# Causal mask as a matmul, plain row maxima, rows normalised on ScalarE, and another order of transfers in an attention layer

## The edit

In the causal layer the mask is no longer added by VectorE. A second matmul adds it to the diagonal block of each query block's scores, identity (bf16) times a 128 x 128 mask (bf16). VectorE takes plain maxima: one instruction gives three blockwise maxima of the first bank (query block 0, and both key blocks of query block 1), one each handles query blocks 2 and 3, and once in four heads a small instruction joins the blockwise maxima. The last step of the layer norm moves from VectorE to ScalarE, as a scaling with an offset; VectorE and GpSimd compute the offset. In both attention layers SyncE loads the stacks of a group at heads 1, 5, 9 and 13, always behind the maxima of that head, instead of at heads 4, 7, 11 and 15; the waits for the writes to DRAM stand there too.

```diff
     cs = sb("cos_sin", [P, 2, S])
-    mask = sb("causal_mask", [P, S], BF16)
-    junk = sb("junk", [P, NM * S], BF16)
+    mask = sb("causal_mask", [P, P], BF16)
+    ident16 = sb("identity_16", [P, P], BF16)
+    blocks = sb("block_max", [P, H, 3])
+    minus_mean = sb("minus_mean", [P, 4])
+    offset = sb("offset", [P, 4])
...
                         mm = pe.matmul(m_ps[:, m_bank(part), col:col + w], qs[0:MAX_ROW, hm, qb * P:(qb + 1) * P],
-                                       kr, start=True, stop=True)
+                                       kr, start=True, stop=not causal)
+                        if causal:
+                            mm = pe.matmul(m_ps[:, m_bank(part), col + qb * P:col + w], ident16[:], mask[:],
+                                           start=False, stop=True)
                         if last_of_part[qb]:
...
+                if causal and s in (13, 14) and exists(b - 1):
+                    i = s - 13
+                    act.wait_ge(rstd_made, 2 * ((b - 1) * 2 + i + 1))
+                    at(act, stored, (b - 1) * DMA)
+                    for n in (2 * i, 2 * i + 1):
+                        ins = act.activation(yo[:, n, :], hb[:, i, n - 2 * i, :], ACT.Identity,
+                                             bias=offset[:, n:n + 1], scale=rstd[:, n:n + 1])
+                    ins.then_inc(y_normed, 1)
                 if QK_AT <= s < QK_AT + NQ and exists(b + 2):
...
             par = b % 2 if isinstance(b, int) else par
-            def normalise(i):
-                dve.wait_ge(rstd_made, (b - 1) * 2 + i + 1)
-                at(dve, stored, (b - 1) * DMA)
-                for t in range(2):
-                    n = 2 * i + t
-                    ins = dve.tensor_scalar(yo[:, n, :], hb[:, i, t, :], mv[:, n, 0:1], rstd[:, n:n + 1],
-                                            ALU.subtract, ALU.mult)
-                ins.then_inc(y_normed, 1)
...
                         chain.then(dve.bn_aggr(mv[:, 2 * i + 1, :], stats[:, 2 * i + 1, :]))
+                        if causal:
+                            dve.tensor_scalar(minus_mean[:, 2 * i:2 * i + 2],
+                                              mv[:, 2 * i:2 * i + 2, 0:1].rearrange("p t e -> p (t e)"),
+                                              -1.0, None, ALU.mult)
                         dve.tensor_scalar(veps[:, 2 * i:2 * i + 2],
...
                                           LN_EPS, None, ALU.add).then_inc(var_made, 1)
-                if causal and qb == 3 and s in (13, 14) and exists(b - 1):
-                    normalise(s - 13)
...
                         n = (bm * H + hm) * NM + part
-                        if causal:
-                            if first == 0:
-                                at(dve, m_reduced, n - NM + 1)
-                                at_alone(dve, m_scored, n + 1, dve_passed)
-                        else:
+                        col = mx[:, hm * TB + qb:hm * TB + qb + 1]
+                        if not causal:
                             dve.wait_ge(m_scored, n + 1)
-                        w = (qb + 1) * P if causal else S
-                        col = mx[:, hm * TB + qb:hm * TB + qb + 1]
-                        scores = m_ps[:, m_bank(part), first:first + w]
-                        if causal:
-                            ins = dve.tensor_tensor_reduce(junk[:, S * part + first:S * part + first + w], scores,
-                                                           mask[:, S - w:S], 1.0, MASKED, ALU.add, ALU.max, col)
-                        else:
-                            ins = dve.tensor_reduce(col, scores, AX.X, ALU.max)
-                        if last_of_part[qb]:
-                            ins.then_inc(m_reduced, 1)
+                            dve.tensor_reduce(col, m_ps[:, m_bank(part), :], AX.X, ALU.max).then_inc(m_reduced, 1)
+                        elif qb == 1:
+                            dve.wait_ge(m_scored, n + 1)
+                            scores = m_ps[:, m_bank(part), 0:3 * P].rearrange("p (i k) -> p i k", k=P)
+                            dve.tensor_reduce(blocks[:, hm, :], scores, AX.X, ALU.max).then_inc(m_reduced, 1)
+                        elif qb >= 2:
+                            if qb == 3 and hm % GH == GH - 1:
+                                dve.wait_ge(m_reduced, n - 1)
+                                four = blocks[:, hm - GH + 1:hm + 1, :]
+                                dve.tensor_tensor(mx[:, (hm - GH + 1) * TB:(hm + 1) * TB].rearrange("p (h q) -> p h q", q=TB)[:, :, 0:2],
+                                                  four[:, :, 0:2], spread(four, [[3, GH], [2, 2]]), ALU.max)
+                            dve.wait_ge(m_scored, n + 1)
+                            dve.tensor_reduce(col, m_ps[:, m_bank(part), 0:(qb + 1) * P], AX.X, ALU.max).then_inc(m_reduced, 1)
...
         if causal:
+            pool.memset(ident16[:], 1.0)
             pool.memset(mask[:], 0.0).then_inc(const_made, 1)
...
-            pool.affine_select(out=mask[:], in_=mask[:], pattern=[[-1, S]], compare_op=ALU.is_ge,
-                               fill=MASKED, base=384, channel_multiplier=1)
+            pool.affine_select(out=mask[:], in_=mask[:], pattern=[[-1, P]], compare_op=ALU.is_ge,
+                               fill=MASKED, base=0, channel_multiplier=1)
+            pool.affine_select(out=ident16[:], in_=ident16[:], pattern=[[-1, P]], compare_op=ALU.is_equal,
+                               fill=0.0, base=0, channel_multiplier=1)
         pool.memset(qs[:].bitcast(F32), 0.0).then_inc(const_made, 1)
...
                     pool.tensor_tensor(rstd[:, half], veps[:, half], mhalf[:], ALU.pow).then_inc(rstd_made, 1)
-                    if not causal:
+                    if causal:
+                        pool.wait_ge(rstd_made, 2 * n + 1)
+                        pool.tensor_tensor(offset[:, half], minus_mean[:, half], rstd[:, half],
+                                           ALU.mult).then_inc(rstd_made, 1)
+                    else:
...
                                      k_parts.rearrange("p r e t -> p (r e) t").bitcast(F32)).then_inc(k_written, DMA)
-                        sp.wait_ge(k_written, (b + 2) * DMA)
                     else:
...
                                          k_parts[:, r, :].bitcast(F32)).then_inc(ks_landed, DMA)
-                    sp.wait_ge(q_written, (b + 2) * DMA)
-                if s in (4, 7, 11, 15) and exists(b + 1):
-                    gt = (4, 7, 11, 15).index(s)
-                    at(sp, e_scored, (b * H + gt * GH + GH) * NE)
-                    hs = slice(gt * GH, (gt + 1) * GH)
-                    for n, (rq, rk) in enumerate(((0, 0), (0, 1), (1, 0))):
-                        for dram, stack, r in ((q_dram, qs, rq), (k_dram, ks, rk))[:2 if causal else 1]:
-                            sp.dma_start(stack[n * HD:(n + 1) * HD, hs, :].bitcast(F32),
-                                         dram[bass.ds(b + 1, 1), r, :, hs, :].rearrange("o d h t -> (o d) h t")
-                                         ).then_inc(stack_landed[gt], DMA)
+                if s % GH == MAX_AT:
+                    bt, gt = (b + 1, g - 1) if g else (b, GROUPS - 1)
+                    if exists(bt):
+                        if gt == 0:
+                            sp.wait_ge(q_written, (bt + 1) * DMA)
+                            if causal:
+                                sp.wait_ge(k_written, (bt + 1) * DMA)
+                        at(sp, e_scored, ((bt - 1) * H + gt * GH + GH) * NE)
+                        hs = slice(gt * GH, (gt + 1) * GH)
+                        for n, (rq, rk) in enumerate(((0, 0), (0, 1), (1, 0))):
+                            for dram, stack, r in ((q_dram, qs, rq), (k_dram, ks, rk))[:2 if causal else 1]:
+                                sp.dma_start(stack[n * HD:(n + 1) * HD, hs, :].bitcast(F32),
+                                             dram[bass.ds(bt, 1), r, :, hs, :].rearrange("o d h t -> (o d) h t")
+                                             ).then_inc(stack_landed[gt], DMA)
                 if s == 5 and exists(b - 1):
```

## What the kernel has to compute

```python
q, k = _rope(q, cos, sin), _rope(k, cos, sin)
scores = jnp.einsum('bhqd,bhkd->bhqk', q, k) * scale
scores = jnp.where(causal, scores, jnp.finfo(jnp.float32).min)
ex = jnp.exp(scores - jnp.max(scores, axis=-1, keepdims=True))
attn = ex / (jnp.sum(ex, axis=-1, keepdims=True) + 1e-08)
o = jnp.einsum('bhqk,bhkd->bhqd', attn, v)
...
x = _layernorm(x + _L0_attn_ref(x, ...))
x = _layernorm(x + _L0_ffn_ref(x, ...))
x = _layernorm(x + _L1_attn_ref(x, ...))
x = _layernorm(x + _L1_ffn_ref(x, ...))
```

## Where the time went without the edit

| | before |
|---|---|
| time, median of 3 (lowest to highest) | 3711.09 us (3705.42 to 3715.33) |
| profiled execution: its time, its span | 3715.23 us, 3713.5 us |
| TensorE, VectorE, ScalarE, GpSimd busy | 80%, 62%, 49%, 42% |
| stretch 60 to 1140 us (first attention): TensorE, VectorE, ScalarE busy | 918.22, 762.63, 545.74 us |
| the same stretch: granted TensorE clock, DMA share | 0.92, 0.53 |
| stretch 2330 to 3380 us (second attention): TensorE, VectorE, ScalarE busy | 993.45, 789.49, 626.67 us |

### One profiled run, no edit

One profiled execution on the slowest core, in us unless ns is written; L12 is line 12 of the kernel. 1 busy time (PEld: TensorE's weight loads), 2 busy tenths in 40 slices (PEclk: granted clock), 3 DMA queues, 4 the chain that ended last, 5 costly groups with the idle time before them and its releaser, 6 DMA issues. The chain is left out here.

```text
span 3713.5 us, 68083 instructions
## 1 busy us (share of the span) xinstructions
PE 2963.6 (80%) x18456; PEld 2134.6 (57%) x18456; DVE 2288.4 (62%) x6534; ACT 1813.0 (49%) x3390; POOL 1550.7 (42%) x1687
## 2 busy tenths in 40 slices
PE   5888888888876566299999418999999999996575
PEld 3656555565655455199999404555555555555575
DVE  4677777777754344344444456877777777774466
ACT  2555455555543222166666434665665666662154
POOL 5454545454426666388788530011110110113556
PEclk8999999999887777599999758999999999996588
DMA  4655465646524545488888873222232232213432
GB/s 101 112 112 110 92 126 98 125 90 127 91 74 161 176 165 173 128 141 144 142 142 145 200 243 67 69 64 53 62 76 53 58 79 53 58 48 115 152 105 86
DMA packets 297202, 410.13 MB, mean 110 GB/s; under 512 B 37534, under 2 KB 243871, under 8 KB 287648
## 3 DMA queue, kind: packets, MB, share of 16 engines
q1 hardware_dynamic: 238880, 317.43, 35.3%
q0 software_dynamic: 57984, 88.91, 11.9%
HBM read 214.31 MB, written 189.27 MB: 109 GB/s over the span
## 5 line engine op out<-in xcount | busy, mean ns | idle before, releaser
L479 ACT ACTIVATE l_probs<-l_ps_exp 128x512 f32<-128x512 f32 (+1 forms) x1792 | 959.6, 568 | 745.8 <-PE l_ps_exp L353 728.5
L333 PE MATMUL l_ps_max<-l_k_stack,l_q_stack 126*128 126x512 f32 (+3 forms) x2048 | 762.5, 408 | 108.0 <-DVE l_row_max L660 72.5
L663 DVE TENSOR_REDUCE l_row_max<-l_ps_max 128x1 f32<-128x512 f32 x1024 | 683.1, 687 | 247.4 <-PE l_ps_max L333 214.2
L353 PE MATMUL l_ps_exp<-l_q_stack,l_k_stack 128*128 128x512 f32 (+3 forms) x2048 | 710.9, 390 | 56.9 <-DMA l_q_stack<-l_max_parts 41.8
L333 PEld LDWEIGHTS l_ps_max<-l_k_stack,l_q_stack 126*128 126x128 f32 x2048 | 386.5, 199 | 455.2 <-DVE l_row_max L663 261.0
L660 DVE CUSTOM_DVE_ANT_0 l_junk<-l_ps_max,l_causal_mask 128x128 bf16<-128x128 f32 (+3 forms) x1024 | 459.4, 483 | 251.4 <-PE l_ps_max L333 237.0
L353 PEld LDWEIGHTS l_ps_exp<-l_q_stack,l_k_stack 128*128 128x128 f32 x2048 | 405.0, 198 | 266.4 <-ACT l_probs L479 101.5
L377 PE MATMUL l_ps_o<-l_probs,l_v_ones 128*32 128x512 f32 (+3 forms) x4096 | 496.1, 558 | 15.6 <-ACT l_o_raw L471 12.1
L697 POOL TENSOR_SCALAR_AFFINE_SELECT l_probs<-l_probs 128x384 f32<-128x384 f32 (+1 forms) x512 | 204.4, 422 | 408.0 <-ACT l_probs L479 407.6
L724 POOL TENSOR_TENSOR l_x_residual<-l_x_residual,l_b_out 128x1024 f32<-128x1024 f32 x32 | 76.4, 2387 | 678.8 <-DMA l_x_residual<-x 678.8
L1734 POOL DMA_INDIRECT e_sorted_rows<-e_x_rows,e_positions x256 | 266.8, 1042 | 168.2 <-issue 143.2
(11 more groups left out here) (306 smaller groups left out, 6647.1 us busy)
## 6 DMA issues: line engine op xcount, KB each, us to landing
l_q_stack<-l_q_stacked SPq DMA_DIRECT2D x384, 128.0 KB, 3.9
e_x_tile<-e_sorted_rows SPq DMA_DIRECT2D x272, 138.0 KB
l_q_stacked<-l_q_parts SPq DMA_DIRECT2D x32, 1024.0 KB, 5.3
l_k_stack<-l_k_stacked SPq DMA_DIRECT2D x192, 128.0 KB, 6.0
l_x_to_turn<-x SPq DMA_DIRECT2D x32, 512.0 KB, 5.1
l_k_stacked<-l_k_parts SPq DMA_DIRECT2D x16, 1024.0 KB, 4.5
l_x_residual<-x SPq DMA_DIRECT2D x32, 512.0 KB, 4.5
x<-l_y_out SPq DMA_DIRECT2D x32, 512.0 KB, 4.7
```

The source lines that it names most:

```text
L333: mm = pe.matmul(m_ps[:, m_bank(part), col:col + w], qs[0:MAX_ROW, hm, qb * P:(qb + 1) * P], kr, start=True, stop=True)
L353: mm = pe.matmul(e_ps[:, e_bank(s, bk), col:col + w], kr, qs[:, s, q0:S], start=True, stop=True)
L479: act.activation(probs[:, g % 2, j, c * S:c * S + width[c]], e_ps[:, e_bank(s, c), 0:width[c]], ACT.Exp, scale=SCALE).then_inc(e_exped, 1)
L663: ins = dve.tensor_reduce(col, scores, AX.X, ALU.max)
```

## Timing with the edit

The edit cost 5.2% of the run time.

| | before | after |
|---|---|---|
| time, median (lowest to highest) | 3713.10 us (3705.42 to 3715.33, 4 runs) | 3902.35 us (3898.84 to 3909.42, 4 runs) |
| ratio to before | | 1.0516, 95% interval 1.0494 to 1.0538 |
| profiled execution: its time, its span | 3715.23, 3713.5 us | 3909.42, 3907.7 us |
| last score matmul of the first attention starts at | 1057.5 us | 1235.8 us |
| second attention, first to last such matmul | 2266.0 to 3351.6 us | 2444.6 to 3543.6 us |

The kernel is 5.2% slower: 189 us. Of the 194 us by which the span grew, the first attention has 178 us.

A forecast was written before the change was run, and what follows sets the result against it. TensorE was taken to bound the first attention, with waits for others; mask matmuls +40, VectorE's relief -50 and maxima sent first -16 summed to -26 us, so 3685 us, with 3630 to 3740 us held likely.

The forecast's parts named there:

- 16 us gained by sending the maxima first: First attention: maxima sent ahead of the stack loads land sooner; a new wait takes most of it back, leaving 16 us gained.
- some 3 us later: First attention, SyncE: with the maxima sent first, the stack loads leave some 3 us later while their user comes sooner.
- 48 us wait for the maxima: First attention: TensorE's idle time for the maxima's transfer, 18.9 us over 100 heads, 48 us for 256; most could go.
- The mask matmuls, 40 us: First attention, TensorE: four small matmuls a head, 113 us in all, partly hidden in waits; about 40 us stays.
- the 0.11 us assumed: First attention, TensorE: time taken for each small mask matmul, from four back-to-back weight loads with 128-column matmuls in 0.45 us.
- VectorE's relief, -50 us: First attention: VectorE about 0.6 us a head shorter, so two thirds of TensorE's 74 us wait for it goes.
- The strongest way to the other side: First attention: mask matmuls hide nowhere, TensorE pays 113 us against 66 saved, about 3758 us; slower at all given 0.25.
- The second attention should stay as it is: Second attention: no change in time expected, although SyncE's order changes there too.

## Looking back

### Why the prediction was wrong

**The main cause.** The forecast was 3685 us, 26 us faster; the kernel is 189 us slower. The cause is the new place of the stack loads in SyncE's list: behind a wait for the split maxima. With that alone put into the kernel before, it took 3877.76 against 3704.08 us (ratio 1.0477); with the loads put back to their old heads and all else of the change kept, 3739.41 us (ratio 1.0098, against 1.0516 for the whole change).

**Why it costs so much.** What stands behind a wait in SyncE's list left after it, however long its own inputs had been ready. In the kernel before, SyncE stood 41 times at the loads until TensorE had read the old stack, so they left as soon as their place was free; in the changed kernel it stands in the wait for the maxima at all 64 groups, and behind that only twice for TensorE. SyncE's waits in the first attention (line, releaser; us in total, times, longest), before and after:

```profile
SPq L764 <- DVE l_max_parts L574: 443.0, 50, 15.9
SPq L793 <- PE l_ps_exp L353: 104.5, 41, 3.5
```

```profile
SPq L778 <- DVE l_max_parts L579: 791.5, 64, 18.9
...
SPq L809 <- PE l_ps_exp L359: 1.5, 2, 1.0
```

In one turn of the changed kernel the split maxima left from 679.02 us, the six loads from 681.76 us, the last at 685.97 us; TensorE was ready for the scores that need them at 689.30 us and started them at 693.54 us. Such waits come in 43 of the 64 groups, 132.4 us in all, and not evenly: 15 at the groups loaded at head 1, where two more transfers stand ahead of the loads, make 76.1 us, 4 to 6 us each as a rule; most of the others are of 1 to 2 us, and the groups loaded at head 9 have none. Over the stage the DMA engines are not short, their share fell from 0.54 to 0.46; but around that wait it was 0.97, so the loads shared them with other transfers, and how fast they would land alone was not measured. Nor are the new heads too late by themselves: with the loads at those heads, but ahead of the wait, the kernel took 3751.84 us (ratio 1.0139).

**The stall also slows the work behind it.** Stretches of the changed kernel around two waits, one of 4.76 us at the turn of the loop over batches and the one for key stacks just told (stretch, length, then busy us and count of TensorE, its weight loads, VectorE, ScalarE and GpSimd, granted clock, DMA share, GB/s):

```profile
655.00:662.00 7.00, 7.00 (x53) 4.51 (x53) 5.36 (x16) 5.47 (x12) 5.52 (x9) 1.00 0.09 26
662.00:667.90 5.90, 1.17 (x13) 0.64 (x12) 1.74 (x4) 1.37 (x3) 5.87 (x7) 0.79 0.89 141
667.90:672.00 4.10, 4.07 (x19) 2.34 (x19) 1.88 (x4) 1.79 (x3) 0.00 (x0) 0.50 0.30 100
672.00:676.00 4.00, 4.00 (x34) 2.13 (x27) 1.93 (x2) 2.66 (x5) 2.36 (x4) 0.96 0.02 6
...
688.00:693.50 5.50, 1.30 (x11) 1.09 (x10) 1.01 (x2) 0.28 (x1) 0.77 (x2) 0.93 0.97 173
693.50:698.00 4.50, 4.46 (x19) 2.34 (x19) 1.80 (x3) 1.19 (x2) 0.00 (x0) 0.50 0.33 126
```

After each of the two waits the granted clock is 0.50, the level of 1.2 GHz, where it had been 1.00 ahead of the first; in the stretch from 672.00 us it was 0.96 again. "TensorE: Matmul & The Clock Gate" in the Trainium skill, in its Part 1 on the clock gate, has these two levels and lets the engine's recent activity choose between them; the trace agrees. Over the whole stage (the changed kernel first, then the one with the loads put back):

```profile
79.00:1236.00 1157.00, 984.05 (x6627) 640.17 (x6627) 653.33 (x1481) 552.08 (x1033) 475.54 (x759) 0.89 0.46 91
```

```profile
78.00:1079.00 1001.00, 914.47 (x6631) 605.29 (x6630) 648.76 (x1482) 552.56 (x1033) 483.19 (x760) 0.96 0.53 105
```

The stage is 156 us longer. TensorE's idle time grew from 1001.00 - 914.47 = 86.5 to 1157.00 - 984.05 = 173.0 us, by 86 us; the other 70 us is busy time of the same matmuls, at 0.89 of full clock instead of 0.96. Ends of matmuls are modelled, so this split is rough. With the order alone put into the kernel before, the stage grew by 162 us, of which 127 us were idle time and 35 us busy time, at 0.88 instead of 0.93 of full clock.

Step by step:

- *The step that failed: 16 us gained by sending the maxima first.* The forecast let the stack loads leave "some 3 us later", and took the new wait for them to give back most, but not all, of a 48 us wait for the maxima. The gain came: the wait for the maxima is gone from the changed kernel's rows. The loss was mis-sized: 3 us fits loads that leave right behind the maxima's two transfers at the old time, but the loads now stand behind the wait for the maxima as well. Over batches 2 to 14 the first load of a group left 20.0, 13.5, 24.7 and 23.4 us (medians, for the loads now at heads 1, 5, 9 and 13) before TensorE came to that group's scores; in the changed kernel it was 6.8, 7.5, 12.8 and 6.7 us, so 6 to 17 us later and not 3. Where a group had to wait, 12.0, 8.8 and 8.5 us passed from the first load's issue to its scores (heads 1, 5 and 13). So the order, counted as 16 us gained, cost 174 us when put alone into the kernel before. The slower clock behind the stalls had no term at all.
- *The mask matmuls, 40 us.* Measured with and without them: 40.6 us. That the sum agrees is partly luck. Up to 17.0 us of it are five waits of 3.0 to 4.1 us without a releaser, where a pass of the loop over batches begins, which the forecast did not have; all three kernels with mask matmuls have five such waits, and those without them none above 0.2 us. What ends them is not shown. A single mask matmul was cheaper than the 0.11 us assumed: between the starts of the score matmuls of 384 and 512 columns lie 0.224 us with it and 0.178 us without (medians over 256 heads, loads in their old place), about 0.045 us. The same page of the Trainium skill, in its section "Wait — 56ns, not 53.3ns?", gives 55.6 ns between matmuls of 128 columns at full clock; by it 1024 of them are 57 us, an estimate.
- *VectorE's relief, -50 us.* Missed. Without the mask matmuls and with the loads in their old place the kernel took 3698.80 against 3704.08 us, ratio 0.9991 (0.9974 to 1.0007). TensorE's wait for VectorE did fall, from 29.0 us in 100 heads to 8.3 us in 107, but waits for ScalarE and GpSimd grew in its place: 33.8 to 48.6 us for ScalarE on the weight loads. Over the whole first attention the wait for VectorE fell from 72.5 to 23.0 us, the 50 us of the forecast; but a wait that is taken away uncovers the next one, and the forecast counted all of it as time. In the profiles, whose executions lie 21 us apart where the medians lie 5 us apart, the first attention of that kernel still ends 26 us earlier, and its second attention is 15 us longer.
- *The strongest way to the other side.* It was sought in the mask matmuls (3758 us), and they cost 40.6 us. The order of SyncE's list, counted as a gain, was not doubted.
- *The second attention should stay as it is.* The new order does leave it alone: with the order alone it spans 1085.2 us, and 1085.6 before. With the other parts it is 10 to 16 us longer in single profiles (1099.0 in the changed kernel), though their code is for the first one. Part of it is TensorE's wait for the row maxima there, 22.4 us before and 32.0 us in the changed kernel. Why is open; nothing was run for it.

### What to carry to other kernels

A transfer queue that is fed by one program is only as early as the waits that stand ahead of it in that program. Before moving a load in it, write down for each turn of the loop when its new predecessor's wait ends, add the issues (here 0.3 to 0.4 us each, often more) and the landing (here 5 us in the median), and compare with the time of first use. Do it for every group and not for one: here one group had time to spare and another was 5 us short. Loads whose inputs are long ready belong ahead of a wait for something fresh.

### What the runs showed that was not expected

TensorE came out of waits of 4 to 5 us at a granted clock of 0.50, for the 4.1 and 4.5 us that were looked at; in the whole stage this went with some 70 us of longer matmul time beside 86 us of idle time. And the waits of TensorE with "issue" as releaser were not those for the loads: they stayed, at 17.0 and 25.4 us, when the loads were moved to leave earlier, and went only with the mask matmuls (0.6 us). A wait with no releaser is placed by where and how often it comes, here once in two batches, before it is added to another.
